# Local attention on 8 cores: values as the stationary operand in 64-column tiles, probabilities normalised on GpSimd before they are transposed

**Profile.** How to read it: one execution, slowest core, us unless ns; L and a number is a source line. 1 busy time by engine, 2 the same in 40 slices (tenths; PEclk the granted TensorE clock), 3 DMA queues, 4 the chain that set the end, 5 groups by cost and what they waited for, 6 DMA issues and landing times.

```text
span 805.8 us, 12516 instructions; the slowest of 8 cores (798.1 to 805.8 us)
## 1 busy us (share of the span) xinstructions
PE 701.6 (87%) x4116; PEld 470.8 (58%) x4116; DVE 422.3 (52%) x1373; ACT 479.6 (60%) x1224; POOL 171.0 (21%) x134
## 2 busy tenths in 40 slices
PE   3799788789988999999977678989989989989985
PEld 1566556547673444443465347767758757767675
DVE  1477787544432423324773355664665566556551
ACT  3577878744554644533313267687677768767763
POOL 0353150030000000000040143422431342244130
PEclk9999989999999999999998899999999999999998
DMA  8800000093000000003000302012021030100000
GB/s 264 265 9 1 2 2 1 2 284 124 1 1 0 1 0 0 1 0 132 0 1 1 131 2 79 1 54 79 2 81 53 1 132 1 54 1 1 1 1 4
DMA packets 13270, 35.70 MB, mean 44 GB/s; under 512 B 1812, under 2 KB 9496, under 8 KB 11800
## 3 DMA queue, kind: packets, MB, share of 16 engines
q1 hardware_dynamic: 13208, 34.91, 13.2%
HBM read 34.84 MB, written 0.07 MB: 43 GB/s over the span
## 4 chain that ended last, share of the span: by engine, by line
PE 56%; DVE 20%; ACT 15%; issue 7%; DMA 0%; SPq 0%; ACTq 0%; DVEq 0%
PE pq L1079 7%; PE pr L1069 7%; PE pq L1028 3%; PE ps L396 3%; PE ps L1268 3%; PE pq L1221 3%; DVE CTX L1882 3%; PE pq L1104 3%; PE pq L674 3%; DVE CTX L1870 3%; DVE stat L1866 3%; ACT REL L1482 2%; PE ps L708 2%; PE ps L1287 2%; PE pr L1255 2%
## 5 line engine op out<-in xcount | busy, mean ns | idle before, releaser
L936 POOL TENSOR_TENSOR CTX<-CTX 128x512 f32<-128x512 f32 x48 | 61.1, 1272 | 231.8 <-DVE CTX L1882 231.8
L1482 ACT ACTIVATE REL<-REL,stat 128x128 f32<-128x128 f32 (+1 forms) x192 | 69.1, 408 | 45.4 <-DVE stat L1794 45.2
L1371 ACT ACTIVATE WORK<-WORK,small 128x256 f32<-128x256 f32 x128 | 64.0, 501 | 25.6 <-DVE small L1635 25.5
L1255 PEld LDWEIGHTS pr<-CTX,REL 128*128 128x128 f32 x576 | 72.6, 191 | 9.4 <-issue 5.3
L1255 PE MATMUL pr<-CTX,REL 128*128 128x65 f32 x576 | 77.2, 270 | 0.8
L1394 ACT ACTIVATE WORK<-pq,VEC 128x512 f32<-128x512 f32 x64 | 43.6, 688 | 50.7 <-PE pq L1079 50.7
L1794 DVE CUSTOM_DVE_ANT_0 REL<-pq,CST 128x128 f32<-128x128 f32 (+1 forms) x192 | 49.8, 303 | 34.3 <-PE pq L1221 33.9
L1635 DVE CUSTOM_DVE_ANT_0 WORK<-pq,REL 128x256 f32<-128x256 f32 x128 | 48.7, 419 | 26.8 <-PE pq L998 26.8
L1079 PE MATMUL pq<-WORK,MOE 128*128 128x512 f32 x128 | 60.5, 608 | 1.1 <-DVE WORK L1662 1.1
L1069 PE MATMUL pr<-WORK,MOE 128*128 128x512 f32 x128 | 58.6, 595 | 0.0
L921 POOL TENSOR_TENSOR WORK<-WORK,stat 128x2048 f32<-128x2048 f32 x2 | 7.2, 3624 | 231.6 <-DVE stat L1722 231.6
(11 more groups left out here) (258 smaller groups left out, 1518.3 us busy)
## 6 DMA issues: line engine op xcount, KB each, us to landing
MOE<-in_wfq SPq DMA_DIRECT2D x3, 1536.0 KB, 6.5
WORK<-in_wfq SPq DMA_DIRECT2D x3, 1536.0 KB, 6.7
MOE<-in_we SPq DMA_DIRECT2D x2, 2048.0 KB, 14.2
CTX<-in_ctxT SPq DMA_DIRECT2D x1, 3202.0 KB, 26.2
REL<-in_rel SPq DMA_DIRECT2D x1, 3072.0 KB, 17.9
CTX<-in_ctxN SPq DMA_DIRECT2D x4, 768.0 KB
REL<-in_wd SPq DMA_DIRECT2D x1, 2048.0 KB, 21.8
MOE<-in_wfo SPq DMA_DIRECT2D x3, 512.0 KB, 3.4
```

Source lines behind the costliest of these rows:

```text
L936: nc.gpsimd.tensor_tensor(dst, dst, T2F3[:, m % 2, :], ALU.add).then_inc(f_add, 1)
L1255: last = nc.tensor.matmul(OB[:, c:c + DH + 1], PTF4[:, n % 2, i, :], VF4[:, buf, 4 * k + 2 * j + r, :], start=(i == terms[0][0]), stop=(i ...
L1371: last = nc.scalar.activation(NPA4[:, u % 4, i, :], NPA4[:, u % 4, i, :], ACT.Exp, scale=-1.0, bias=small[:, 240 + 2 * (u % 4) + i:241 + 2 ...
L1482: last = nc.scalar.activation(PF3[:, n % 3, c:c + seg], NSF[:, n % 3, r * seg:(r + 1) * seg], ACT.Exp, bias=NMX[:, n % 3, r:r + 1], scale= ...
```

**Starting point.**

- time, median of 3: 806.27 us (806.18 to 830.12)
- profiled execution: 807.58 us, its span 805.8 us on the slowest core (798.1 to 805.8 over the cores)
- busy over the span: PE 701.6, VectorE 422.3, ScalarE 479.6, GpSimd 171.0 us
- busy in one layer, 645.0 to 701.0 us of the span: PE 50.87, VectorE 33.27, ScalarE 41.17, GpSimd 18.27 of 56.0 us
- granted TensorE clock in that layer: 1.00
- chain that ended last, whole span: PE 56%, VectorE 20%, ScalarE 15%, issue 7%

**Reference program.**

```python
def local_attention(q, k, v):          # (b, h, n, d)
    ...                                # windows of w = 32; look() puts the window before beside each one
    bk2, bv2 = (look(bk), look(bv))
    mask = (it < jb) | (it > jb + w) | (jb == -1)
    sim = jnp.einsum('bhwie,bhwje->bhwij', bq, bk2) * QK_SCALE
    sim = jnp.where(mask, -jnp.finfo(sim.dtype).max, sim)
    attn = jax.nn.softmax(sim, -1)
    out = jnp.einsum('bhwij,bhwje->bhwie', attn, bv2)
    return out.reshape(b, h, n, d)
...
for i in range(DEPTH):                 # DEPTH = 6
    x = attn_layer(shift_tokens(x), Wqkv[i], q_scale[i], k_scale[i], Wo[i]) + x
    x = ffn_layer(shift_tokens(x), ln_g[i], ln_b[i], W1[i], b1[i], W2[i], b2[i]) + x
return x
```

**Modification.**

- The values become the stationary operand (64 columns, one head) and the transposed probabilities the moving one, so the output comes out transposed at once; two heads go to the two halves of PE's columns. The transposition of the output, its copy on ScalarE and the division on VectorE go; VectorE copies the finished output from PSUM instead, once for two units.
- The sum comes from the exponential itself (accum_out); VectorE takes the reciprocal, and GpSimd multiplies the probabilities with it before they are transposed. The column of ones goes.
- The exponential, the normalisation, the transposition and the product each lie a slot apart; buffers for probabilities grow from 3 to 4, those for transposed ones from 2 to 4.
- For tile 1, the 32 keys of tile 0 are gathered for four heads (two units) into one block of 128 columns and transposed once; the values of these keys are spread by four DMAs for each layer into a zeroed tile, each head's at the rows that answer to its place in that block.
- On GpSimd, the additions and normalisations of the next projection are set at other places, one by one between the units.

```diff
@@ -121,8 +121,7 @@
 def slot_jobs(g, u):
     jobs = [(g, "qk", u + 2)] if u + 2 < CH else []
     jobs += [(g + 1, "qk", 0), (g + 1, "qk", 1)] if u == AHEAD and g + 1 < 2 * DEPTH else []
-    jobs += [(g, "o", u // 2 - 2)] if u >= 4 and u % 2 == 0 else []
-    return jobs + ([(g, "p", u - 1)] if 1 <= u <= UNITS else [])
+    return jobs + ([(g, "p", u - 2)] if 2 <= u <= UNITS + 1 else [])
...
         a = 0
-        VF, a = carve(a, 3 * NH * (DH + 1))
+        VF, a = carve(a, 3 * NH * DH)
...
+        PTF, a = carve(a, 4 * 3 * P)
+        VHF, a = carve(a, 2 * NH * DH)
+        PHF, a = carve(a, 2 * P)
...
-        VF4 = VF.rearrange("p (n h k) -> p n h k", n=3, k=DH + 1)
+        VF4 = VF.rearrange("p (n h k) -> p n h k", n=3, k=DH)
...
-        ONF = REL[:, 2048:2560].rearrange("p (n c m) -> p n c m", n=2, c=2)
-        PF3 = REL[:, 2560:2560 + 3 * 512].rearrange("p (n k) -> p n k", n=3)
-        PTF4 = REL[:, 4096:4096 + 2 * 512].rearrange("p (n i q) -> p n i q", n=2, i=4)
+        PF3 = REL[:, 2048:2048 + 4 * 512].rearrange("p (n k) -> p n k", n=4)
+        PTF4 = PTF.rearrange("p (n i q) -> p n i q", n=4, i=3)
...
+        VHF4 = VHF.rearrange("p (n h k) -> p n h k", n=2, k=DH)
...
-        RCF = stat[:, 456:464].rearrange("p (n r) -> p n r", n=2)
+        SUF, RCF = (stat[:, 456 + 8 * z:464 + 8 * z].rearrange("p (n r) -> p n r", n=4) for z in range(2))
...
+            def spread_values(layer):
+
+                sp.wait_ge(f_va, len(VALUES) * (2 * layer + 1))
+                if layer == 0:
+                    sp.wait_ge(f_zero, 1)
+                if layer >= 2:
+                    sp.wait_ge(f_o, UNITS * (2 * (layer - 2) + 2))
+                for r in range(2):
+                    for i in range(2):
+                        at_row = WIN * (2 * r + i)
+                        sp.dma_start(VHF4[at_row:at_row + WIN, layer % 2, 2 * i + r:NH:4, :],
+                                     VF4[P - WIN:P, layer % 2, 2 * i + r:NH:4, :]).then_inc(ld_vh[layer % 2], 16)
+
+            spread_values(0)
...
 
                 sp.wait_ge(f_qp, len(PROJ) * (2 * (layer - 2) + 2))
                 load_queries(layer)
+                spread_values(layer - 1)
                 sp.wait_ge(tile[1], at(layer - 2, "w2") + 1)
                 load_rest(layer)
+            spread_values(DEPTH - 1)
...
-            nc.gpsimd.memset(PF3[:, :, :], 0.0).then_inc(f_zero, 1)
-
...
+            def core(g, p, layer, slot, amid):
+                if 1 <= slot <= UNITS:
+
+                    n = unit(g, slot - 1)
+                    both = PF3[:, n % 4, :].rearrange("p (r k) -> p r k", r=2)
+                    q2 = both[:, :, P:2 * P]
+                    pool.wait_ge(f_rc, n + 1)
+                    if p:
+
+                        if n // 2 >= 2:
+                            m = n // 2 * 2 - 3
+                            pool.wait_ge(f_t, job_of(m // UNITS, "p", m % UNITS) + 1)
+                        halo = PHF[:, n // 2 % 2 * P + n % 2 * 2 * WIN:n // 2 % 2 * P + (n % 2 + 1) * 2 * WIN]
+                        nc.gpsimd.tensor_tensor(halo.rearrange("p (r k) -> p r k", r=2), both[:, :, P - WIN:P],
+                                                RCF[:, n % 4, :].unsqueeze(2).to_broadcast([P, 2, WIN]), ALU.mult)
+                    nc.gpsimd.tensor_tensor(q2, q2, RCF[:, n % 4, :].unsqueeze(2).to_broadcast([P, 2, P]), ALU.mult).then_inc(f_sc, 1)
+                amid()
+
+            POOL = {(6, AFTER): ((0, "add"),), (7, BEFORE): ((1, "add"),), (7, AFTER): ((0, "norm"),), (8, AFTER): ((1, "norm"), (3, "add")),
+                    (9, AFTER): ((4, "add"), (3, "norm"), (4, "norm"))}
...
@@ -1222,45 +1257,44 @@
                                                     QKT[rows, k0:k0 + seg], start=True, stop=True)
                             if i == 1:
                                 last.then_inc(f_s, 1)
+                if 4 <= slot and slot % 2 == 0:
+
+
+                    k = (slot - 4) // 2
+                    n = unit(g, 2 * k)
+                    pe.wait_ge(f_pt, job_of(g, "p", 2 * k + 1) + 1)
+                    pe.wait_ge(f_va, len(VALUES) * g + (1 if k < UNITS // 4 else 2))
+                    if n:
+                        pe.wait_ge(f_on, n // 2)
+                    if p:
+                        pe.wait_ge(ld_vh[layer % 2], 64 * (layer // 2 + 1))
+                    for j in range(2):
+                        for z in range(p + 1):
+                            for r in range(2):
+                                h = 4 * k + 2 * j + r
+                                v = VHF4[:, layer % 2, h, :] if z else VF4[:, 2 if p else layer % 2, h, :]
+                                turned = PTF4[:, (n + 1) % 4, 2, :] if z else PTF4[:, (n + r) % 4, j, :]
+                                last = nc.tensor.matmul(OB[DH * r:DH * r + DH, j * P:(j + 1) * P], v, turned, start=(z == 0), stop=(z == p))
+                                if (j, z) == (1, p):
+                                    last.then_inc(f_o, 1)
                 amid()
-                if slot >= 4 and slot % 2 == 0:
-
-                    k = slot // 2 - 2
-                    j = job_of(g, "o", k)
-                    pe.wait_ge(f_on, g * UNITS // 2 + k + 1)
+                if 2 <= slot <= UNITS + 1:
+                    u = slot - 2
+                    n, j = unit(g, u), job_of(g, "p", u)
+                    pe.wait_ge(f_sc, n + 1)
                     pe.wait_ge(f_pt, j - 2)
                     for i in range(2):
-                        last = nc.tensor.transpose(TR[j % 3][:, i * P:(i + 1) * P], ONF[:, k % 2, i, :], ident)
+                        last = nc.tensor.transpose(TR[j % 3][:, i * P:(i + 1) * P], PF3[:, n % 4, (2 * i + 1) * P:(2 * i + 2) * P], ident)
+                    if p and u % 2:
+
+                        halo = PHF[:, n // 2 % 2 * P:(n // 2 % 2 + 1) * P]
+                        last = nc.tensor.transpose(TR[j % 3][:, 2 * P:3 * P], halo, ident)
                     last.then_inc(f_t, 1)
-                if 1 <= slot <= UNITS:
-                    u = slot - 1
-                    n, j = unit(g, u), job_of(g, "p", u)
-                    pe.wait_ge(f_e, n + 1)
-                    pe.wait_ge(f_pt, j - 2)
-                    for i, c in enumerate((P, 3 * P) if p == 0 else range(0, 4 * P, P)):
-                        last = nc.tensor.transpose(TR[j % 3][:, i * P:(i + 1) * P], PF3[:, n % 3, c:c + P], ident)
-                    last.then_inc(f_t, 1)
-                if 2 <= slot < UNITS + 2:
-
-                    u = slot - 2
-                    (k, r), n = divmod(u, 2), unit(g, u)
-                    pe.wait_ge(f_pt, job_of(g, "p", u) + 1)
-                    pe.wait_ge(f_va, len(VALUES) * g + (1 if u < UNITS // 2 else 2))
-                    if u % 2 == 0 and n:
-                        pe.wait_ge(f_on, g * UNITS // 2 + k)
-                    for j in range(2):
-                        c = (2 * j + r) * (DH + 1)
-                        terms = [(j, layer % 2)] if p == 0 else [(2 * j, layer % 2), (2 * j + 1, 2)]
-                        for i, buf in terms:
-                            last = nc.tensor.matmul(OB[:, c:c + DH + 1], PTF4[:, n % 2, i, :], VF4[:, buf, 4 * k + 2 * j + r, :],
-                                                    start=(i == terms[0][0]), stop=(i == terms[-1][0]))
-                    last.then_inc(f_o, 1)
-
...
-                    pe.wait_ge(f_pt, job_of(2 * layer + q, "o", UNITS // 2 - 1) + 1)
+                    pe.wait_ge(f_on, UNITS // 2 * (2 * layer + q + 1))
...
@@ -1474,29 +1508,24 @@
                     n = unit(g, slot)
                     seg = (P, SEGF)[p]
                     act.wait_ge(f_mx, n + 1)
-                    if n >= 3:
-
-                        act.wait_ge(f_t, job_of((n - 3) // UNITS, "p", (n - 3) % UNITS) + 1)
+                    if n >= 4:
+
+                        m = (n - 4) // 2 * 2 + 1
+                        act.wait_ge(f_t, job_of(m // UNITS, "p", m % UNITS) + 1)
                     for r in range(2):
                         c = 2 * P * (r + 1) - seg
-                        last = nc.scalar.activation(PF3[:, n % 3, c:c + seg], NSF[:, n % 3, r * seg:(r + 1) * seg], ACT.Exp,
-                                                    bias=NMX[:, n % 3, r:r + 1], scale=-1.0)
+                        last = nc.scalar.activation(PF3[:, n % 4, c:c + seg], NSF[:, n % 3, r * seg:(r + 1) * seg], ACT.Exp,
+                                                    bias=NMX[:, n % 3, r:r + 1], scale=-1.0, accum_out=SUF[:, n % 4, r:r + 1])
                     last.then_inc(f_e, 1)
                 amid()
-                if slot >= 4 and slot % 2 == 0:
-                    k = slot // 2 - 2
-                    j = job_of(g, "o", k)
+                if 2 <= slot <= UNITS + 1:
+                    u = slot - 2
+                    n, j = unit(g, u), job_of(g, "p", u)
+                    blocks = 2 + p * (u % 2)
                     act.wait_ge(f_t, j + 1)
```

(62 more changed lines are left out.)

**Effect.** Change in run time: +4.0%.

The changed kernel took 849.91 us (median of 4, 838.79 to 901.38). The ratio to the kernel before is 1.040, with a 95% interval of 1.038 to 1.043: 4% slower. The median includes executions in which one die ran at a lower clock; the ratio leaves them out. The profiled execution took 838.79 us and stands against 807.58 us before.

The account below looks back on a forecast made before the run. No engine was taken as full in the local layers; a chain of waits hops between PE, VectorE and ScalarE, so savings count in part. PE -12, waits -9, ScalarE +3 us: 806 - 18 = 788 us, range 772 to 808.

Parts of the forecast that it names:

- PE loses 23 us, half of it on the path, 12 us gained: Local layers, PE: 168 fewer transposes save 18.5 us, value passes 5 us; half of 23 us counts, 12 us.
- 576 value passes: Local layers, PE: from 0.84 to 0.65 us per eight in half-width tiles, up to 14 us less; 5 us counted.
- The hand-overs a slot apart remove 9 us of waits: PE's waits for the exponential and normalised output, 12.3 + 5.9 us, should go; half of 18 us counts, 9 us.
- ScalarE gains 39 us of accumulator reads, a fifth of a net 14 us returns, 3 us: Local layers: 192 reads of 0.204 us add 39 us, fewer copies save 18 and 7 us; 3 us comes back.
- the copies of 512 columns that shrink: ScalarE: 48 copies, said to be tile 0's, shrink from 512 to 256 or 384 columns, about 7 us saved.
- The strongest opposite way: Reads pace each slot: 39 us in full against about 21 us saved, about 824 us; slower by over 2%: 0.14.
- GpSimd takes the normalisation, with room: Local layers: GpSimd takes over the normalisation and has room for it; no time counted.

**Why the prediction was wrong.**

The prediction gave 788 us (772 to 808): less work on PE and relaxed hand-overs, partly given back by the accumulator reads. The kernel came out 4% slower, a ratio of 1.040.

The main cause is that the time of a layer is set by a chain through the other tile's projection, on VectorE, ScalarE, PE and GpSimd, and the change put new work and a longer queue into that chain, while what it took out shortened it little. At full clock the additions cost up to 3.85 us per layer: 1.4 us for a small VectorE clamp (the maximum of 128x16 squared norms with a constant) that now lies beside more of GpSimd's operations (without it a layer fell from 58.18 to 56.82 us), 1.2 us for the accumulator reads (without them from 56.82 to 55.62 us), 1.05 us for a value product that the new order puts ahead of a projection product on PE (put back, 59.47 to 58.42 us) and 0.2 us for the order on GpSimd and VectorE. PE, now emptier and waiting longer, then falls to half clock once in almost every group, another 2.0 us: with idle PE time filled by transpositions that nobody reads, the layer fell from 61.44 to 59.47 us. Against that stands a gain of 0.3 us, since with all of these out of the way, and at full clock, a layer took 55.62 us where the kernel before took 55.95 us; together this is the 5.5 us by which a layer grew. The 0.3 us may still be too high: the kernel before was timed with the clamp, a median of 0.27 us each time, and the 55.62 us are without it.

- *PE loses 23 us, half of it on the path, 12 us gained.* This step failed. The saving itself was larger than forecast: beside the 168 transpositions, 576 value passes went from 105 to 64 ns, an estimated 24 us where 5 us were counted. But all that the change saved came to 0.3 us per layer net, about 2 us in all. The half was taken from no row. In one layer of the kernel before (548.28 to 604.23 us), these rows of the removed or shortened kinds stood on the chain of waits, beside one product of 0.84 us at 559.15 us (start us, us, what; L1255 is the value product, L1233 the transposition of the output):

```profile
558.35 0.37 PE pq L1233 x2
...
574.22 0.84 PE pr L1255 x8
...
575.79 0.44 PE pq L1233 x2
...
589.75 0.43 PE pr L1255 x4
...
602.77 0.44 PE pr L1233 x2
```

  That is 2.11 us of value passes out of an estimated 10 us per layer (96 of 105 ns), and 1.25 us of output transpositions. The value passes did not leave the chain either: a product is now made for two units at once, and its sixteen passes hold the chain for 1.03 us where eight took 0.84 us. In the layer of 55.62 us they were still 2.7 us of it. Which other links took up the rest is not shown.
- *The hand-overs a slot apart remove 9 us of waits.* This step failed too. The two waits that it named, of PE for the exponential and for the normalised output, disappeared, and others came: 27.8 us of PE's transpositions waiting for GpSimd. The new order was not only later by a slot; it also put the value product ahead of a projection product, whose start moved from about 1 us behind its predecessor's to 3.3 us at full clock and 4.2 us where the clock fell.
- *ScalarE gains 39 us of accumulator reads, a fifth of a net 14 us returns, 3 us.* The recorded length of a read was nearly right (0.188 us, 36 us in all, against 0.204 and 39 us), but not what it adds: a read lies partly beside the exponentials around it, and without the reads ScalarE was busy only 2.78 us less per layer (39.92 to 37.14 us), an estimated 17 us over six layers. So ScalarE did not grow by 14 us; it was busy 5 us less than before. What lies on the chain was nonetheless too small in the sum: 1.2 us per layer, about 7 us. (A small slip besides: the copies of 512 columns that shrink are tile 1's, not tile 0's; the 7 us counted for them do not change.) The strongest opposite way that the prediction named, all 39 us in full and 824 us, had the direction and this mechanism, at more than five times its size; it was about a fifth of the loss per layer.
- *GpSimd takes the normalisation, with room.* Its room was there (16.2 of 31.7 us busy), but its operations held VectorE's clamp: 0.78 us, ending with the GpSimd addition at 754.2 us of the trace. The Trainium skill, "SBUF — State Buffer", section "SBUF: two separate sides", calls the port pair that the two engines share an exclusive lock: of a GpSimd operation and a VectorE operation that uses the pair (in a two-port mode, or with two SBUF inputs), the one that starts later waits for the whole instruction of the other. The trace agrees, since the clamp begins 0.53 us into a GpSimd addition of 1.27 us and ends 0.04 us behind it; no run shows in which mode the clamp ran.
- *The clock* was not in the sum at all. The kernel before had 1.00 in every group, and nothing was set aside for the case that a thinner PE loses it; it cost 2.0 us per layer.

**What to carry to other kernels.**

Before counting what a change removes, find the chain that sets the period and ask of every new or moved instruction whether it stands ahead of a link of that chain in its engine's program; here 23 us or more of removed PE work brought 2 us net, and a few short insertions cost up to 3.85 us per layer. An engine that is made emptier is not only idle: PE lost its clock, so a change that takes work from PE needs the granted clock in its forecast. Where several chains are nearly equal, as here, undoing one delay may show nothing (the normalisation moved ahead gained 0.1 us in one tile and lost 0.2 us in the other) until the others are gone; build the undoing up step by step and see whether the sum closes.

**What the hardware showed that was not expected.**

- A VectorE maximum of 128x16 numbers with a constant took 0.165 us with GpSimd idle and 0.78 us beside a GpSimd addition, ending with it. All 24 executions of this line on the slowest core of the kernel after (duration in ns as least, median and largest, then first and last start in us); on five other cores the median was 316 to 324 ns, and in the kernel before 268 to 271 ns on every core:

```profile
L1902 DVE TENSOR_SCALAR stat<-stat x24: 164/523/1107, 460.1 to 801.4; 128x16 f32<-128x16 f32 x24
```

- The clock fell without a long pause of PE: 1.3 us of waiting, one projection product, 1.15 us of waiting, and the next passes ran at 1.2 GHz (0.69 us for four against 0.44 us). The Trainium skill, "TensorE: Matmul & The Clock Gate", section "Part 1: The HAM clock gate", says that the slow state is the default and that activity releases it; the trace agrees in so far as filling PE's waits with transpositions kept the clock at 1.00.
- Value passes of 128 columns with 64-column stationary tiles, two heads in the two halves of PE's columns, went at 64 ns each, against 105 ns for passes of 65 columns with a 128-column stationary operand.
